# The gamma step of the experts' rows, in three of four batches, moved from VectorE to GpSimd

## The chip, the cores and the metric

One core of a Trainium2 chip runs the whole program. The metric is the device time of one execution in microseconds; the kernel before has three runs, and their median counts. Engines: PE is TensorE, DVE is VectorE, ACT is ScalarE, POOL is GpSimd, SP is SyncE, which here only issues DMAs.

## The reference

A decoder layer over x of shape (4, 512, 256): causal self attention with rotary embedding (16 heads of 16), cross attention on a context of (4, 512, 192), and a mixture of 8 experts with top-1 routing. The change touches the input of the last part:

```python
x = x + _L0_ffn_ref(_layernorm(x), ...)

# in _L0_ffn_ref
tokens = inputs.reshape(-1, H)
residual = tokens
tokens = _layer_norm(tokens, ln_gamma, ln_beta)      # second normalisation
logits = tokens @ gate_weight.T
top1 = jnp.argmax(logits, axis=-1)
dispatch = dispatch.at[top1, slot].add(tokens * keep[:, None])
h = gelu(einsum('ech,ehi->eci', dispatch, wi)); expert_out = einsum('eci,eih->ech', h, wo)
out = residual + weight[:, None] * expert_out[top1, slot]
```

The row is normalised twice, so the second normalisation is a further factor per row, `scale2`; then gamma multiplies and beta is added per column.

## The kernel before

A batch is 512 rows, T = 4 tiles of 128 rows by 256 columns. The attention is cut into eight segments (`SEGMENTS`), (0, b) for self and (1, b) for cross attention of batch b, in the order (0,0) (0,1) (0,2) (1,0) (0,3) (1,1) (1,2) (1,3), each of four jobs (four heads each) of 16 slots. In every slot TensorE makes scores (L760, three PSUM banks, VectorE takes row maxima at L1053) and transposed scores (L780, two banks, ScalarE exponentiates at L624), and the values product (L796).

All other work is put into slots as "fills" by `add_fills`: for instance `("lny", b)` is a first normalisation, `("qc", b)` and `("kc", b)` project queries and keys, `("vc", b)` the values. The output of `qc` and `kc` is split into bfloat16 parts, written to DRAM by SP (L442) and loaded again as stacks of heads, `qst` and `kst` (L418, L420), four loads for each half of the heads. The fills of the expert input of batch b stand in the segment after (1, b):

- `("fin", b)`, parts 0 to 6, at slots 14 to 20 behind the start of the segment's third job. VectorE computes statistics, both factors (`rstd2`, and `scale2` at L1164 and L1165), and in parts 4 and 5 the normalised rows `xn` (L1012, four tiles). In part 6 VectorE forms `tok = xn * scale2 * gamma` (L1173), GpSimd adds beta (L592) tile by tile and then forms `xn + xb`, the residual, in place (L595), and SP stores that as `resid` (L466).
- `("tT", b)`: TensorE transposes `tok` (L741), four tiles for each of two halves, each behind its `tok_ready`; ScalarE moves the result to `xnT` (L617).
- `("logit", b)`: gate product; VectorE finds the maximum (L1088 and on).
- `("rank", b)`: slot numbers (L1115 to L1129), then GpSimd scatters the rows of `tok` to DRAM (L600).

Every engine runs its instructions in program order: the list `walk()`, that is slot by slot with the fills behind their slot. SP does too: the store of `resid` waits for `res_ready`, and whatever SP has to issue after it waits with it. For batches 0 and 1 that is the loads of the next segment's `kst`, for which `stack_next()` is called four slots after `fin`'s last part. TensorE's first score of a segment waits for the first half of both stacks.

After the last segment come the experts: loads of slots from DRAM, products with split weights, gathers, and the output.

Of the kernel before, what the change touches and what calls it, by code (L numbers as in the profile page):

```python
# [10 lines left out]
ALU = mybir.AluOpType  # L11
# [3 lines left out]
B, S, D = 4, 512, 256  # L15
DC = 192
H, HD = 16, 16
E, I, CAP = 8, 1024, 512
N_TOK = B * S
T = S // P  # L20
# [157 lines left out]
def build(nc, x, ctxT, consts, constb, ones, wqkv, wo, xwq, xwkv, xwo, bq, bk, rows5, gateT, wi, wo_e, out):  # L178
    cnt = Counts()
# [5 lines left out]
    with ExitStack() as stack:  # L185
        def sb(name, shape, dt=F32):
            return stack.enter_context(nc.sbuf_tensor(name, shape, dt))

        def sem(name):
            return stack.enter_context(nc.semaphore(name))  # L190
# [28 lines left out]
        bv_sb, gam_sb, bet_sb = (rows_sb[:, n, :] for n in (2, 3, 4))  # L219
        gate_sb = sb("gate_sb", [P, C, E])  # L220

        xn = [sb("xn0", [P, T, D]), sb("xn1", [P, T, D])]
        tok = sb("tok", [P, T, D])
# [11 lines left out]
        scale2 = sb("scale2", [P, T])  # L235
# [48 lines left out]
        def v_rows(p, t0, t1):  # L284
            return V[p][:, t0:t1, 0:H * VS].rearrange("p t (h d) -> p t h d", d=VS)
# [15 lines left out]
        d_cst, d_w, d_ctx, d_out, d_zero = (sem(n) for n in ("d_cst", "d_w", "d_ctx", "d_out", "d_zero"))  # L301
# [5 lines left out]
        xn_ready = sem("xn_ready")  # L307
# [12 lines left out]
        pv_full, pv_moved = sem("pv_full"), sem("pv_moved")  # L320
        res_ready, d_res = sem("res_ready"), [sem(f"d_res{b}") for b in range(B)]
        tokg_ready, tok_ready = sem("tokg_ready"), sem("tok_ready")
        ez_ready, oh_ready = sem("ez_ready"), sem("oh_ready")
        idx_ready, d_scat = sem("idx_ready"), sem("d_scat")
        chain = sem("chain")
# [9 lines left out]
        def wait(eng, s, value):  # L335

            if value > 0:
                eng.wait_ge(s, value)
# [36 lines left out]
        def moved(eng, *names):  # L375

            for n in (0, 1):
                wait(eng, ring_moved[n], max([cnt.ring[name] // 2 + 1 for name in names if cnt.ring[name] % 2 == n], default=0))
# [172 lines left out]
        @block.gpsimd  # L551
        def _(pool):
            pool.memset(onesb[:, :], 1.0).then_inc(c_ready, 1)
            pool.memset(count[:, :], 0.0).then_inc(c_ready, 1)
            pool.memset(tok[:, :, :], 0.0).then_inc(z_ready, 1)
            for p in range(2):
                pool.memset(v_rows(p, 0, T)[:, :, :, HD:VS], 1.0).then_inc(v_ready, 1)
                pool.memset(V[p][:, :, H * VS:VW], 1.0).then_inc(v_ready, 1)

            def add_bias(a, b):  # L560

                f = ("lnx", "lny")[a], b
                pool.wait_ge(xn_ready, (cnt.norm[f] + 1) * T)
                pool.wait_ge(d_w, 16 * 8)
                for t in range(T):
                    ins = pool.tensor_tensor(xb[b][:, t, :], xb[b][:, t, :], bo_sb[a], ALU.add)  # L566
                ins.then_inc(bias_ready, 1)

            def fill(f, n):
                kind, b = f[0:2]  # L570
                if kind == "lnx" and n == 5 and b > 0:
                    add_bias(0, b)
                if f == ("v", 0) and n == 1:
                    add_bias(0, 0)
                if kind == "lny" and n == 5:
                    add_bias(1, b)
                if kind == "qk":
                    moved(pool, f + (n,))
                    pool.tensor_tensor(rot[:, n, :], rot[:, n, :], rs[:, n % 2, :], ALU.add).then_inc(rot_ready, 1)
                if kind in SPLIT_KINDS and n > 0:  # L580
                    k = cnt.split[f + (n - 1,)]
                    pool.wait_ge(mid_ready, k + 1)
                    pool.tensor_tensor(part(f, n - 1, 2), rem32[:, k % 2, :], part(f, n - 1, 1), ALU.subtract).then_inc(lo_ready, 1)  # L583
                if f == ("fin", B - 1) and n == 0:
                    for k in (0, 1):
                        pool.wait_ge(w_hi_ready, k + 1)
                        weights_low(pool, 0, k, wi_lo_ready)
                if kind == "fin" and n == 6:

                    for t in range(T):  # L590
                        pool.wait_ge(tokg_ready, b * T + t + 1)
                        pool.tensor_tensor(tok[:, t, :], tok[:, t, :], bet_sb, ALU.add).then_inc(tok_ready, 1)  # L592

                    k = cnt.norm[f] % 2
                    pool.tensor_tensor(xn[k][:, :, :], xn[k][:, :, :], xb[b][:, :, :], ALU.add).then_inc(res_ready, 1)  # L595
                if kind == "rank":
                    pool.wait_ge(idx_ready, b + 1)
                    pool.wait_ge(d_zero, 16 * E)
                    for t in range(T):
                        pool.indirect_dma_start(disp[:, :], bass.IndirectOffsetOnAxis(ap=sidx[:, t:t + 1], axis=0),  # L600
                                                tok[:, t, :], None).then_inc(d_scat, 16)

            for w in walk():
                if w[0] == "fill":
                    fill(*w[1:])
            for par in range(2):
                wait_credit(pool, d_y[par], 8 * E)
            for n in range(16):
                pool.indirect_dma_start(yg[:, n, :], None, ydram[:, :],  # L609
                                        bass.IndirectOffsetOnAxis(ap=gidx[:, n // T, n % T:n % T + 1], axis=0)).then_inc(d_yg[n], 16)  # L610
# [347 lines left out]
        def _(dve):  # L958
# [176 lines left out]
            def fill(f, n):  # L1135
                kind, b = f[0:2]
                if kind == "lnx" and n == 0:
                    dve.wait_ge(d_x[b], 16)
                if kind in ("lnx", "lny"):
                    norm_part(f, n)  # L1140
                if kind == "qk":
                    dve.wait_ge(d_cst, 48)
                    rope(f, n)
                if kind == "kc":
                    dve.wait_ge(d_w, 16 * 8)
                if kind in SPLIT_KINDS and n < PARTS_OF[kind] - 1:
                    split(f, n)
                if kind == "vc":
                    full(dve, f + (n,))
                    src = bank(f + (n,)).rearrange("p (t h d) -> p t h d", t=2, h=H)  # L1150
                    for i in range(2):
                        ins = dve.tensor_tensor(v_rows(PAR[1, b], 2 * n + i, 2 * n + i + 1)[:, 0, :, 0:HD], src[:, i, :, :],
                                                bv_sb.rearrange("p (h d) -> p h d", h=H), ALU.add)
                    moves(ins, f + (n,))
                if kind == "o":
                    dve.wait_ge(bias_ready, cnt.bias[("lnx", "lny")[f[2]], b] + 1)
                    full(dve, f + (n,))
                    rows = xb[b][:, 2 * n:2 * n + 2, :]
                    moves(dve.tensor_tensor(rows, bank(f + (n,)).rearrange("p (t d) -> p t d", t=2), rows, ALU.add), f + (n,))
                    moved(dve, f + (n,))  # L1160
                if kind == "fin" and n < 6:
                    norm_part(f, n)
                    if n == 3:
                        link(dve.tensor_tensor(scale2[:, :], var2[:, 0, :], rstd2[:, 0, :], ALU.mult))  # L1164
                        link(dve.tensor_tensor(scale2[:, :], scale2[:, :], rstd2[:, 1, :], ALU.mult))  # L1165
                if kind == "fin" and n == 6:
                    dve.wait_ge(d_w, 16 * 8)
                    if b == 0:
                        dve.wait_ge(d_zero, 16 * E)
                    dve.wait_ge(xn_ready, (cnt.norm[f] + 1) * T)  # L1170
                    wait(dve, d_scat, b * (16 * T))
                    for t in range(T):
                        dve.scalar_tensor_tensor(out=tok[:, t, :], in0=xn[cnt.norm[f] % 2][:, t, :], scalar=scale2[:, t:t + 1], in1=gam_sb,  # L1173
                                                 op0=ALU.mult, op1=ALU.mult).then_inc(tokg_ready, 1)
                if kind == "logit":
                    if b == B - 1:
                        dve.wait_ge(tok_ready, B * T)
                        for k in (2, 3):
                            dve.wait_ge(w_hi_ready, k + 1)
                            weights_low(dve, 0, k, wo_lo_ready)  # L1180
                    route_logits(f)
                if kind == "rank":
                    route_ranks(f)
# [4 lines left out]
            for f, n in AHEAD:  # L1188
                fill(f, n)
# [109 lines left out]
```

## Time and profile before

| | us |
|---|---|
| median of three runs | 853.38 |
| lowest, highest | 849.54, 857.49 |
| the profiled execution | 857.4 |
| its span, first to last instruction | 855.4 |
| TensorE busy | 700.7 |
| VectorE busy | 551.6 |
| ScalarE busy | 416.8 |
| GpSimd busy | 140.3 |
| mean granted clock of TensorE | 0.906 |

The rows further down are read like this: a row of the timeline has the start, the length, the engine, the line of the kernel, the operation, what it writes and reads, and in brackets how long the engine was idle before it and what ended that. Neighbouring instructions of one line are merged (x4 is four of them, and the length is that of all). Times are us from the start of the span. An engine named with q (SPq, ACTq) issues a DMA; the row is the issue, not the transfer.

### The profile page before, as it was taken

What the parts mean: (1) busy time and instruction counts of PE and PEld (TensorE: products, weight loads), DVE (VectorE), ACT (ScalarE), POOL (GpSimd) and SP (SyncE); (2) the same over time, 40 slices, a digit from 0 to 9 for tenths busy, and PEclk for the clock granted to TensorE, in tenths of its full rate; (3) what the DMA queues carried; (4) which work ended last, traced back from release to release, by engine and by line L of the source; (5) the groups of instructions that cost most, each with busy time, mean ns of one, the idle gap of its engine ahead of it and who ended that gap; (6) DMA issues with size and microseconds to landing.
All of it is one profiled execution on the core that took longest, in us unless ns stands there. A gap on an engine that the chain in (4) does not pass through costs nothing. (4 is left out here: it accounts for less than half of the span.)

```text
span 855.4 us, 12616 instructions
## 1 busy us (share of the span) xinstructions
PE 700.7 (82%) x4360; PEld 392.6 (46%) x4361; DVE 551.6 (64%) x1338; ACT 416.8 (49%) x848; POOL 140.3 (16%) x145
## 2 busy tenths in 40 slices
PE   5578889989989999987999897889786369999950
PEld 2334445545533433553343233423223268998940
DVE  4387667675688776578867868777732536576543
ACT  1206436545543666433655564466363056586530
POOL 2432022011112201133010111300212400000015
PEclk9779999989979999988999898999797569999985
DMA  9564912921920560456066016740000155285276
GB/s 234 146 122 90 169 41 81 177 66 54 148 41 2 107 117 1 80 111 101 1 113 130 2 37 112 154 168 0 26 26 0 44 204 180 116 285 189 116 243 223
DMA packets 63854, 90.99 MB, mean 106 GB/s; under 512 B 7156, under 2 KB 54772, under 8 KB 61236
## 3 DMA queue, kind: packets, MB, share of 16 engines
q1 hardware_dynamic: 60216, 85.82, 41.4%
q0 software_dynamic: 1536, 4.20, 1.5%
q8 instruction: 32, 0.52, 0.3%
q10 hardware_dynamic: 2048, 0.27, 0.2%
q14 instruction: 22, 0.18, 0.1%
HBM read 62.74 MB, written 27.26 MB: 105 GB/s over the span
## 5 line engine op out<-in xcount | busy, mean ns | idle before, releaser
L1053 DVE TENSOR_REDUCE mx<-ps 128x1 f32<-128x512 f32 (+3 forms) x512 | 282.8, 585 | 135.5 <-PE ps L763 70.2
L624 ACT ACTIVATE prob<-ps 128x512 f32<-128x512 f32 (+3 forms) x512 | 250.4, 519 | 230.6 <-PE ps L782 125.3
L780 PE MATMUL ps<-qst,kst 98*128 98x512 bf16 (+3 forms) x512 | 180.8, 357 | 29.9 <-ACT prob L624 20.8
L760 PE MATMUL ps<-kst,qst 96*128 96x512 bf16 (+3 forms) x512 | 176.6, 360 | 32.0 <-DVE mx L1053 24.2
L780 PEld LDWEIGHTS ps<-qst,kst 98*128 98x128 bf16 x512 | 50.4, 99 | 178.9 <-ACT prob L624 117.1
L796 PE MATMUL ps<-prob,v 128*32 128x512 f32 (+3 forms) x1024 | 122.4, 552 | 4.7 <-ACT pv_sb L691 3.5
L760 PEld LDWEIGHTS ps<-kst,qst 96*128 96x128 bf16 x512 | 52.3, 102 | 69.4 <-DVE mx L1053 39.8
L583 POOL TENSOR_TENSOR parts<-rem,parts 128x512 bf16<-128x512 f32 x32 | 36.9, 1156 | 207.7 <-ACT parts L644 207.7
L782 PE MATMUL ps<-cstb 128*128 128x128 bf16 x256 | 58.3, 228 | 0.0
L763 PE MATMUL ps<-cstb 128*128 128x128 bf16 x256 | 58.1, 229 | 0.0
L746 PE MATMUL ps<-wqkv_sb,xnT 128*128 128x512 f32 (+1 forms) x128 | 50.1, 534 | 2.9 <-issue 1.4
L1220 DVE TENSOR_TENSOR h_lo<-h_all,h_hi 128x256 fp32r<-128x256 f32 (+1 forms) x64 | 31.5, 491 | 32.3 <-ACT h_all L710 32.1
L709 ACT ACTIVATE h_hi<-ps 128x256 fp32r<-128x256 f32 (+1 forms) x64 | 29.3, 458 | 38.0 <-PE ps L915 37.7
L566 POOL TENSOR_TENSOR xb<-xb,rows_sb 128x256 f32<-128x256 f32 x32 | 22.2, 724 | 148.8 <-DVE xn L1012 148.8
L937 PE MATMUL ps<-w_hi,h_hi 128*128 128x256 f32 x160 | 45.9, 287 | 0.7
L915 PE MATMUL ps<-x_hi,w_hi 128*128 128x256 f32 (+1 forms) x128 | 41.7, 326 | 5.0 <-issue 2.8
L937 PE MATMUL ps<-w_lo,h_hi 128*128 128x256 f32 x160 | 45.3, 283 | 0.0
L937 PE MATMUL ps<-w_hi,h_lo 128*128 128x256 f32 x160 | 45.3, 283 | 0.0
L356 DVE TENSOR_TENSOR w_lo<-w_raw,w_hi 128x1024 fp32r<-128x1024 f32 x34 | 43.5, 1281 | 1.3 <-POOL tok L592 1.3
L796 PEld LDWEIGHTS ps<-prob,v 128*32 128x32 f32 x1024 | 20.6, 110 | 45.8 <-issue 24.6
L915 PE MATMUL ps<-x_lo,w_hi 128*128 128x256 f32 (+1 forms) x128 | 40.3, 315 | 0.0
L915 PE MATMUL ps<-x_hi,w_lo 128*128 128x256 f32 (+1 forms) x128 | 40.2, 314 | 0.0
(124 smaller groups left out, 1019.5 us busy)
## 6 DMA issues: line engine op xcount, KB each, us to landing
spill<-parts SPq DMA_DIRECT2D x32, 384.0 KB, 2.9
w_raw<-in_wi SPq DMA_DIRECT2D x10, 1024.0 KB, 6.2
w_raw<-in_wo_e SPq DMA_DIRECT2D x10, 1024.0 KB, 8.5
qst<-spill SPq DMA_DIRECT2D x15, 384.0 KB, 5.4
qst<-spill SPq DMA_DIRECT2D x45, 128.0 KB, 6.3
kst<-spill SPq DMA_DIRECT2D x15, 384.0 KB, 7.8
kst<-spill SPq DMA_DIRECT2D x45, 128.0 KB, 8.4
dsp<-disp SPq DMA_DIRECT2D x11, 512.0 KB, 7.5
```

Source lines behind the costliest of these rows:

```text
L356: eng.tensor_tensor(w_lo[:, par, q], w_raw[:, par, q], w_hi[:, par, q].bitcast(F32), ALU.subtract).then_inc(ready, 1)
L583: pool.tensor_tensor(part(f, n - 1, 2), rem32[:, k % 2, :], part(f, n - 1, 1), ALU.subtract).then_inc(lo_ready, 1)
L624: act.activation(prob[:, kt, h, q0:S], e_bank[n % N_E][:, q0:S], ACT.Exp, scale=SCALE).then_inc(e_done, 1)
L746: mm = pe.matmul(dst, lhsT(c), rhs(c), start=(c == 0), stop=(c == n_chunks - 1))
L760: mm = pe.matmul(dst[:, o:o + w], qst[p][0:SROWS, h, qt * P:(qt + 1) * P], kst[p][0:SROWS, h, 0:w], start=True, stop=True)
L763: mm = pe.matmul(dst[:, o + w - P:o + w], identb, maskqb, start=False, stop=True, skip_group_check=True)
L780: mm = pe.matmul(dst[:, q0:S], kst[p][0:XROWS, h, kt * P:(kt + 1) * P], qst[p][0:XROWS, h, q0:S], start=True, stop=True)
L782: mm = pe.matmul(dst[:, q0:q0 + P], identb, maskkb, start=False, stop=True, skip_group_check=True)
L796: mm = pe.matmul(pv_bank[32 * hh:32 * hh + 32, q0:S], V[PAR[a, b]][:, kt, VS * (GH * g + hh):VS * (GH * g + hh) + 2 * HD], prob[:, kt, hh, ...
L915: mm = pe.matmul(dst, lhsT(c), rhs(c), start=(k == 1), stop=(k == 3 * chunks))
L937: mm = pe.matmul(r_bank[half][:, i * D:(i + 1) * D], lhs[:, n, q], wo_of(rhs, par)[:, n, :], start=(n == 0 and i == 0 and k == 0), stop=(n ...
L1053: i = dve.tensor_reduce(mx[:, JOBS.index(j) % 2, hh, qt:qt + 1], s_bank[k % N_S][:, o:o + w], AX_X, ALU.max)
```

## The change

For batches 0, 1 and 2 GpSimd does the gamma step, in two passes: `tensor_scalar` multiplies the four tiles of `xn` by `scale2` into `tok`, then `tensor_tensor` multiplies them by gamma in place, and then come the beta adds as before. Each pass waits, tile by tile, for the one before (`tokg_ready`, and the new semaphore `gam_ready`). GpSimd takes over the waits on the loaded rows (`d_w`), the cleared slots (`d_zero`), the normalised rows (`xn_ready`) and the scatter of the batch before (`d_scat`). VectorE keeps its waits, and the gamma step of batch 3 alone.

```diff
--- before.py
+++ after.py
@@ -320,6 +320,7 @@
         pv_full, pv_moved = sem("pv_full"), sem("pv_moved")
         res_ready, d_res = sem("res_ready"), [sem(f"d_res{b}") for b in range(B)]
         tokg_ready, tok_ready = sem("tokg_ready"), sem("tok_ready")
+        gam_ready = sem("gam_ready")
         ez_ready, oh_ready = sem("ez_ready"), sem("oh_ready")
         idx_ready, d_scat = sem("idx_ready"), sem("d_scat")
         chain = sem("chain")
@@ -587,7 +588,19 @@
                         weights_low(pool, 0, k, wi_lo_ready)
                 if kind == "fin" and n == 6:
 
+                    if b < B - 1:
+                        pool.wait_ge(d_w, 16 * 8)
+                        pool.wait_ge(d_zero, 16 * E)
+                        pool.wait_ge(xn_ready, (cnt.norm[f] + 1) * T)
+                        wait(pool, d_scat, b * (16 * T))
+                        for t in range(T):
+                            pool.tensor_scalar(tok[:, t, :], xn[cnt.norm[f] % 2][:, t, :], scale2[:, t:t + 1], None, ALU.mult).then_inc(tokg_ready, 1)
+                        for t in range(T):
+                            pool.wait_ge(tokg_ready, b * T + t + 1)
+                            pool.tensor_tensor(tok[:, t, :], tok[:, t, :], gam_sb, ALU.mult).then_inc(gam_ready, 1)
                     for t in range(T):
+                        if b < B - 1:
+                            pool.wait_ge(gam_ready, b * T + t + 1)
                         pool.wait_ge(tokg_ready, b * T + t + 1)
                         pool.tensor_tensor(tok[:, t, :], tok[:, t, :], bet_sb, ALU.add).then_inc(tok_ready, 1)
 
@@ -1169,7 +1182,7 @@
                         dve.wait_ge(d_zero, 16 * E)
                     dve.wait_ge(xn_ready, (cnt.norm[f] + 1) * T)
                     wait(dve, d_scat, b * (16 * T))
-                    for t in range(T):
+                    for t in range(T if b == B - 1 else 0):
                         dve.scalar_tensor_tensor(out=tok[:, t, :], in0=xn[cnt.norm[f] % 2][:, t, :], scalar=scale2[:, t:t + 1], in1=gam_sb,
                                                  op0=ALU.mult, op1=ALU.mult).then_inc(tokg_ready, 1)
                 if kind == "logit":
```

## Rows read from the trace of the kernel before

**Rows 1.** the page: the span, and busy time, share and instructions of each engine

```profile
span 855.4 us, 12616 instructions
...
PE 700.7 (82%) x4360; PEld 392.6 (46%) x4361; DVE 551.6 (64%) x1338; ACT 416.8 (49%) x848; POOL 140.3 (16%) x145
```

**Rows 2.** timeline, batch 0: start, length, engine, line, operation, [idle before and its releaser]

```profile
373.31 0.73 DVE L1012 TENSOR_SCALAR xn<-xb,mv,rstd 128x256 f32<-128x256 f32 x2
...
374.18 2.61 DVE L1173 SCALAR_TENSOR_TENSOR tok<-xn,scale,rows_sb 128x256 f32<-128x256 f32 x4
...
374.75 3.31 POOL L592 TENSOR_TENSOR tok<-tok,rows_sb 128x256 f32<-128x256 f32 x4 [4.67 <-DVE tok L1173]
...
380.39 0.37 SPq L466 DMA_DIRECT2D resid<-xn  x1
380.46 0.69 DVE L1053 TENSOR_REDUCE mx<-ps 128x1 f32<-128x512 f32 x1 [1.41 <-PE ps L763]
...
389.75 0.38 PE L760 MATMUL ps<-kst,qst 96*128 96x512 bf16 x1 [0.74 <-issue]
```

**Rows 3.** L420, batch 0's fourth stack load: duration in ns, start, time to landing

```profile
L420 SPq DMA_DIRECT2D kst<-spill x1: 431/431/431, 382.9 to 382.9; - x1
...
DMA to landing us min/median/max: 6.7/6.7/6.7
```

**Rows 4.** timeline, batch 1

```profile
531.35 0.72 DVE L1012 TENSOR_SCALAR xn<-xb,mv,rstd 128x256 f32<-128x256 f32 x2
...
532.73 1.65 DVE L1173 SCALAR_TENSOR_TENSOR tok<-xn,scale,rows_sb 128x256 f32<-128x256 f32 x4
...
533.27 3.75 POOL L592 TENSOR_TENSOR tok<-tok,rows_sb 128x256 f32<-128x256 f32 x4 [7.04 <-DVE tok L1173]
...
539.36 0.37 SPq L466 DMA_DIRECT2D resid<-xn  x1
...
548.74 0.38 PE L760 MATMUL ps<-kst,qst 96*128 96x512 bf16 x1 [1.47 <-issue]
```

**Rows 5.** L420, third and fourth stack load of batch 1

```profile
L420 SPq DMA_DIRECT2D kst<-spill x2: 431/453/475, 541.4 to 541.9; - x2
...
DMA to landing us min/median/max: 6.3/6.5/6.7
```

**Rows 6.** timeline, batch 2

```profile
606.62 0.72 DVE L1012 TENSOR_SCALAR xn<-xb,mv,rstd 128x256 f32<-128x256 f32 x2
...
608.54 3.74 POOL L592 TENSOR_TENSOR tok<-tok,rows_sb 128x256 f32<-128x256 f32 x4 [51.62 <-DVE tok L1173]
...
610.30 0.39 PE L760 MATMUL ps<-kst,qst 96*128 96x512 bf16 x1 [0.42 <-DVE mx L1053]
...
612.92 0.69 DVE L1053 TENSOR_REDUCE mx<-ps 128x1 f32<-128x512 f32 x1 [0.88 <-PE ps L760]
```

**Rows 7.** waits of TensorE, 300 to 660 us: total us, times, longest

```profile
PE ps L760 <- DVE mx L1053: 17.0, 16, 2.1
...
PE ps L741 <- POOL tok L592: 0.7, 2, 0.4
```

**Rows 8.** GpSimd by line (ns min/median/max, starts), its timeline, its memsets by form

```profile
L566 POOL TENSOR_TENSOR xb<-xb,rows_sb x32: 716/722/740, 33.4 to 477.9; 128x256 f32<-128x256 f32 x32
...
L592 POOL TENSOR_TENSOR tok<-tok,rows_sb x16: 716/812/1697, 374.7 to 668.5; 128x256 f32<-128x256 f32 x16
...
403.85 2.77 POOL L566 TENSOR_TENSOR xb<-xb,rows_sb 128x256 f32<-128x256 f32 x4 [5.65 <-DVE xn L1012]
...
L555 POOL MEMSET tok<- 128x1024 f32 x1 | 0.9, 948 | 0.0
L557 POOL MEMSET v<- 128x64 f32 x2 | 0.4, 202 | 0.0
```

**Rows 9.** the page: lines of the chain of work that ended last

```profile
PE ps L915 4%; PE ps L937 3%; POOL kst L609 1%; ACT h_all L710 1%; ACT h_hi L709 1%; DVE x_lo L1207 1%; ACT w_hi L649 1%; PE ps L900 1%; ACT x_hi L699 1%; DMA kst<-ydram,gidx 1%; DMA dsp<-disp 0%; PE ps L746 0%; DMA ydram<-yb 0%; POOL disp L600 0%; POOL tok L592 0%
```

**Rows 10.** windows: us, busy of PE, PEld, DVE, ACT, POOL, clock, DMA, GB/s

```profile
380.00:385.00 5.00, 5.00 (x34) 3.15 (x32) 2.54 (x6) 2.36 (x6) 0.36 (x1) 0.59 0.73 179
```


## The prediction

> **What bounds the kernel now.** I read the page first: its engine line gives TensorE 82% of the span, VectorE 64%, GpSimd 16% [rows 1]. That looks like an invitation to give GpSimd work. But a share over the whole span says nothing of the places that the change touches, which are three stretches of about 10 us each, so I went on to the timeline around each of the three calls of `("fin", b)`, part 6, for b = 0, 1, 2. There the reader should follow one handover: the last two `xn` tiles (L1012), the gamma step on VectorE (L1173, four tiles), the beta adds on GpSimd (L592, four tiles), the residual add on GpSimd (L595), and then two consumers. The first is TensorE, which transposes `tok` in its own program order (L741 with `tok`). The second is SP, which waits for the residual add before it issues the `resid` store (L466), and has the loads of the next segment's key stack `kst` (L418, L420) queued behind that store.
>
> For batches 0 and 1 the second consumer is the tight one. In batch 0 SP issues `resid` at 380.39, as soon as the residual add is done (it runs straight behind the beta adds, which end at 374.75 + 3.31 = 378.06), and eight stack loads follow [rows 2]. The fourth of them, the last that the first two head groups need, is issued at 382.9 and takes 6.7 us to land, so 389.6 [rows 3]; the next segment's first score runs at 389.75 after 0.74 us of idle TensorE that the trace puts down to "issue" [rows 2]. Batch 1 has the same picture: beta adds to 533.27 + 3.75 = 537.02, `resid` at 539.36 [rows 4], the fourth load at 541.9, with the longer of the two landings there, 6.7, at 548.6 [rows 5], the first score at 548.74 after 1.47 us of idle [rows 4]. In both, the landing and the start of the score differ by under 0.2 us, so I take the stack load to be what ends that wait, although the waits view does not name it. There is no slack, then: these loads start when GpSimd's residual add ends. Batch 2 has no segment with new stacks behind it; there TensorE waits for the beta adds directly, in the middle of the transposes (0.7 us in two waits, the only ones of L741 on L592 before 660 us) [rows 7].
>
> **What the change removes.** VectorE loses twelve L1173 instructions: 2.61 us in batch 0 and 1.65 us in batch 1 [rows 2, 4], and as much in batch 2, 5.9 us in all. What is worth having of that? After each group VectorE works off the score maxima that have piled up and is soon idle, waiting for TensorE: 1.41 us before 380.46 in batch 0 and 0.88 us before 612.92 in batch 2 [rows 2, 6]. So it catches up before the point where the GpSimd chain is delivered, and the 5.9 us are mostly idle time won on an engine that then waits anyway. TensorE does wait for the maxima (17.0 us between 300 and 660 us, [rows 7]); just ahead of batch 2's transposes 0.42 us of it follows the gamma step [rows 6], but TensorE then stands in front of the `tok` transposes, which come later still. I credit nothing, and keep up to 2 us as the other end.
>
> **What it adds, and where.** GpSimd gets four `tensor_scalar` and four `tensor_tensor` per batch, ahead of the four adds that are there. Its chain can start when the last `xn` tile is done instead of one gamma tile later.
>
> - One `tensor_tensor` of 128x256 takes 716 ns at least in L592 and 722 ns as the median of L566; four of them in a row take 2.77 us, 0.69 each [rows 8]. Eight: 5.54 us.
> - One `tensor_scalar` of 128x256 on GpSimd is not in the trace. From below: the memsets, with no input, take 202 ns for 64 columns and 948 ns for 1024 [rows 8], which puts 256 columns at 0.35 us. From above: the two-input form at 0.72 us. It is a one-input pass, between the two; I take 0.5 us, four 2.0 us.
> - The four beta adds now take 3.31, 3.75 and 3.74 us instead of 2.77. They run beside VectorE's gamma tiles: one add takes up to 1.7 us, and in batch 0 it is the gamma tiles that stretch, to 2.61 us from 1.65 [rows 2, 4, 6, 8]. With the gamma step gone from VectorE that loss goes too, and the price of 0.69 for all eight contains this gain.
> - The added waits on `tokg_ready` and `gam_ready` stand behind work that ended three instructions before; I cost them at nothing. If each cost 0.1 us it would be under 1 us in a batch. The waits on `d_w`, `d_zero` and `d_scat` were met long before.
>
> The Trainium skill (GPSIMD Engine Reference, Specifications) says that GpSimd shares its SBUF interfaces with VectorE, with contention when a VectorE instruction has two SBUF inputs. The stretched adds beside L1173 agree.
>
> Now the times. Batch 0: last `xn` at 373.31 + 0.73 = 374.04 [rows 2], start 374.14 (the gap of 0.1 us is that of L1173 to L592), plus 2.0 and 5.54 gives 381.7 for the last beta tile, against 378.06 before: 3.6 us late. Batch 1: last `xn` at 532.07 [rows 4], so 532.17 + 7.54 = 539.7 against 537.02: 2.7 late. Batch 2: last `xn` at 607.34 [rows 6], so 607.44 + 7.54 = 615.0 against 608.54 + 3.74 = 612.28: 2.7 late. Sum 9.0 us. With 0.35 and 0.72 for the `tensor_scalar` each batch moves by -0.6 and +0.9, so 7.2 and 11.7 us.
>
> The same skill (GPSIMD Engine Reference, Engine selection) keeps elementwise work on VectorE and calls GpSimd about twice as slow with two inputs and roughly at line rate with one. With VectorE's own one-input price of 0.37 us (L1012, two in 0.73) as that line rate, an estimate by that page would be 7.4 us in place of 9.0.
>
> **Where the lateness goes.** The residual add is moved whole behind the chain, and with it `resid` and the stack loads. So batch 0's first score of the next segment moves by 3.6 us and batch 1's by 2.7 us. TensorE also stalls earlier, at the first `tok` transpose (the last tile of `tok` comes at 381.7 and 539.7), but that stall lies inside the shift of the later wait and is not added. In batch 2 the transposes themselves are 2.7 us late. TensorE, ScalarE and VectorE then starve together: they hand scores over through three and two banks, and each runs its program in order, so nothing works ahead. Behind the attention the chain of waits has matmuls, the expert steps, the scatter (L600), the beta adds (L592, the last batch's, which keeps VectorE's gamma step) and the gathers in it [rows 9], all behind TensorE's order, and no load of weights, so it shifts whole. Longer idle may also cost clock: after holes in TensorE's work before 376 us the granted clock was 0.59 in 380 to 385 us, with TensorE busy throughout [rows 10]. I put this at 0 to 3 us, and it stands against the up to 2 us above.
>
> So the forecast is +9.0 us. The profiled execution would go from 857.4 (span 855.4, [rows 1]) to 866.4. It is 4 us above the median of 853.38; from that median the forecast is 862.4 us.
>
> **Rivals.**
>
> - *Absorbed.* The stacks land late, but TensorE and VectorE win part back: VectorE has work waiting when it gets air (ranks and norms between 390 and 402 us, where TensorE waits for maxima). For: the 17.0 us of such waits in 300 to 660 us [rows 7]. Against: that work follows the first maximum in program order, so the wait doesn't advance it. A third of the sum might go: about +3 to +6 us, 858 us.
> - *Other side, faster.* VectorE's gamma step is what holds TensorE back, and its 5.9 us come back whole: 847.5 us. This needs GpSimd's chain to end no later than before. In batches 1 and 2 it begins 1.1 us earlier and saves 1.0 us of contention, so the eight new instructions may cost 2.1 us together, 0.26 us each, or 0.14 us in batch 0 (0.6 us earlier, 0.5 us of contention). A two-input pass takes 0.72 [rows 8]. Half of the eight are of that kind, so only a gain on VectorE that no row shows would open this case.
> - *Dearer.* The `tensor_scalar` with a per-partition factor costs more than a two-input pass, or the TensorE clock falls in each of the three holes: +13 to +18 us, about 868 us. At 1.0 us the sum is 9.0 + 12 x 0.5 = 15 us. For: nothing in the trace bounds this form from above for certain. Against: one input is less to read than two.
>
> **How the numbers follow.** Chances: forecast (+7 to +12) 0.52, absorbed 0.26, dearer 0.15, faster 0.07. The range leaves out the faster case and the far end of the dearer one, and allows for the runs' own spread of about 4 us: 855.5 to 870. A change under 1% (8.5 us) is about what a measurement of this kernel can't tell from none. The forecast lies close to that line, 0.36 of its 0.52 above it. Slower by over 1%: 0.36 of the forecast, 0.02 of the absorbed case and 0.15 of the dearer, 0.53. Faster by over 1%: 0.05 of the faster case. Within 1%: the rest, 0.42.
>
> **What would show it.** In the profile after: GpSimd's `tensor_scalar` at 0.35 to 0.72 us; the twelve new adds at 0.69 to 0.72 with none at 1.7; the residual add ending 3.6, 2.7 and 2.7 us later counted from the last `xn` tile's old position; a wait of TensorE at the first score behind batches 0 and 1 that has grown, and one on GpSimd at the `tok` transposes. VectorE's busy time should fall by 5.9 us and its idle time grow by more. The prediction is wrong if the stack loads go out at the old distance, if they land late and the score doesn't wait, or if the `tensor_scalar` is off its bounds.

## The result and the profile after

| | before | after |
|---|---|---|
| median, us | 855.43 (4 runs) | 867.89 (4 runs) |
| lowest to highest | 849.54 to 858.0 | 866.21 to 872.56 |
| profiled execution, us | 857.4 | 872.56 |
| its span | 855.4 | 870.5 |
| mean granted clock | 0.906 | 0.893 |

The ratio is 1.0182, 95% interval 1.0142 to 1.0222: slower. The forecast was +9.0 us; the medians are 12.5 us apart, and the ratio on 855 us makes 15.6, so the size of the loss is known to some 3 us. (Both medians have one or more executions beside the ones that were shown with the forecast, so before is 855.43 here and not 853.38.)

The page after, against [rows 1]:

```profile
span 870.5 us, 12648 instructions
...
PE 710.0 (82%) x4360; PEld 394.2 (45%) x4361; DVE 546.3 (63%) x1326; ACT 417.4 (48%) x848; POOL 157.0 (18%) x169
```

VectorE is busy 5.3 us less, GpSimd 16.7 us more, and the span is 15.1 us longer. These totals can't say why; the three handovers can. Timeline of the changed kernel in batch 0, against [rows 2]; its lines are numbered 13 higher (L1025 is L1012 of before, L773 is L760, L754 is L741, L605 is L592) or 1 higher in SP's part (L467 is L466):

```profile
378.93 0.73 DVE L1025 TENSOR_SCALAR xn<-xb,mv,rstd 128x256 f32<-128x256 f32 x2
...
379.86 3.63 POOL L597 TENSOR_SCALAR tok<-xn,scale 128x256 f32<-128x256 f32 x4 [4.20 <-DVE xn L1025]
...
383.47 2.75 POOL L600 TENSOR_TENSOR tok<-tok,rows_sb 128x256 f32<-128x256 f32 x4
386.19 2.75 POOL L605 TENSOR_TENSOR tok<-tok,rows_sb 128x256 f32<-128x256 f32 x4
...
387.05 1.07 PE L754 MATMUL ps<-cst,tok 128*128 128x128 f32 x2 [3.25 <-POOL tok L605]
...
390.05 0.69 DVE L1066 TENSOR_REDUCE mx<-ps 128x1 f32<-128x512 f32 x1 [7.84 <-PE ps L776]
...
391.28 0.37 SPq L467 DMA_DIRECT2D resid<-xn  x1
...
400.56 0.58 PE L773 MATMUL ps<-kst,qst 96*128 96x512 bf16 x1 [1.78 <-issue]
```

And the fourth stack load (L421), against [rows 3]:

```profile
L421 SPq DMA_DIRECT2D kst<-spill x1: 430/430/430, 393.8 to 393.8; - x1
...
DMA to landing us min/median/max: 6.7/6.7/6.7
```

First, what no edit explains: the last pair of `xn` tiles is at 378.93, 5.6 us later than the 373.31 of [rows 2], before anything that the change touches has run. In this execution the granted clock was lower early on (0.77 in the first 60 us and 0.91 up to 140 us, against 0.83 and 0.98 before), so I count from this pair. From its end at 379.66 the chain starts after 0.20 us, is then `tensor_scalar` 3.63, gamma 2.75, beta 2.75, and ends at 388.94, 9.3 us behind the pair; before it was 378.06 - 374.04 = 4.0 us. So `tok` is 5.3 us late. TensorE stands 3.25 us in front of the first transpose, VectorE is idle 7.84 us (it was 1.41), SP issues `resid` at 391.28 and the fourth load lands at 393.8 + 6.7 = 400.5. The first score starts at 400.56, which is 10.8 us later than at 389.75, 5.2 of it since the `xn` pair.

Batch 1, timeline and the fourth load, against [rows 4, 5]:

```profile
541.05 0.72 DVE L1025 TENSOR_SCALAR xn<-xb,mv,rstd 128x256 f32<-128x256 f32 x2
...
542.04 3.63 POOL L597 TENSOR_SCALAR tok<-xn,scale 128x256 f32<-128x256 f32 x4 [6.11 <-DVE xn L1025]
...
548.38 2.76 POOL L605 TENSOR_TENSOR tok<-tok,rows_sb 128x256 f32<-128x256 f32 x4
...
549.24 0.30 PE L754 MATMUL ps<-cst,tok 128*128 128x128 f32 x1 [0.95 <-POOL tok L605]
...
553.48 0.37 SPq L467 DMA_DIRECT2D resid<-xn  x1
...
562.78 0.38 PE L773 MATMUL ps<-kst,qst 96*128 96x512 bf16 x1 [0.65 <-issue]
```

```profile
L421 SPq DMA_DIRECT2D kst<-spill x1: 430/430/430, 556.0 to 556.0; - x1
```

The chain ends at 551.14, 9.4 us behind the last `xn` tile at 541.77; before it was 5.0. That is 4.4 us late. Issued at 556.0, and with the 6.7 us that this load took too, the last load that is needed lands at 562.7, and the score starts at 562.78. Batch 2, against [rows 6]:

```profile
621.80 0.72 DVE L1025 TENSOR_SCALAR xn<-xb,mv,rstd 128x256 f32<-128x256 f32 x2
...
622.78 3.63 POOL L597 TENSOR_SCALAR tok<-xn,scale 128x256 f32<-128x256 f32 x4 [51.51 <-DVE xn L1025]
...
629.11 2.75 POOL L605 TENSOR_TENSOR tok<-tok,rows_sb 128x256 f32<-128x256 f32 x4
...
629.97 1.07 PE L754 MATMUL ps<-cst,tok 128*128 128x128 f32 x2 [3.98 <-POOL tok L605]
...
632.86 0.69 DVE L1066 TENSOR_REDUCE mx<-ps 128x1 f32<-128x512 f32 x1 [6.40 <-PE ps L773]
```

The chain ends 9.3 us behind 622.52, where it was 4.9: 4.4 us late, and here it is TensorE's wait of 3.98 us at the transposes, with VectorE idle 6.40 us (it was 0.88).

The waits of TensorE over the attention's second half, against [rows 7] (us in total, times, longest):

```profile
PE ps L773 <- DVE mx L1066: 16.0, 13, 2.2
...
PE ps L754 <- POOL tok L605: 9.8, 10, 4.0
...
PE ps L773 <- issue: 2.4, 2, 1.8
```

The waits on GpSimd in front of the transposes of `tok` went from 0.7 to 9.8 us. Those on the maxima fell from 17.0 to 16.0. That is not VectorE's relief: in the last experiment, where VectorE keeps its gamma step, they are 16.1.

Last, the tail. At the end of the attention the changed execution is 18.4 us behind, at the last normalisation only 14.3. Rows of before and then of after, from the last move of the values product to the last `xn`:

```profile
646.24 0.60 ACT L691 ACTIVATE pv_sb<-ps 128x512 f32<-128x512 f32 x1 [1.18 <-PE ps L796]
...
651.61 6.43 PE L746 MATMUL ps<-xwo_sb,attT 128*128 128x256 f32 x16 [0.78 <-ACT attT L617]
...
663.91 1.39 DVE L1012 TENSOR_SCALAR xn<-xb,mv,rstd 128x256 f32<-128x256 f32 x4
```

```profile
664.59 0.60 ACT L704 ACTIVATE pv_sb<-ps 128x512 f32<-128x512 f32 x1 [1.18 <-PE ps L809]
...
668.68 3.69 PE L759 MATMUL ps<-xwo_sb,attT 128*128 128x256 f32 x16 [0.83 <-ACT attT L630]
...
678.23 1.38 DVE L1025 TENSOR_SCALAR xn<-xb,mv,rstd 128x256 f32<-128x256 f32 x4
```

The sixteen matmuls of the output projection took 6.43 us in the one execution and 3.69 us in the other. The kernels are the same there; the granted clock over them was 0.56 in the first case, mostly the lower of the two levels, and 1.00 in the second. So the 15.1 us of span are made of 5.6 us ahead of the change, 12.7 us from batch 0's `xn` pair to the end of the attention, 4.0 us less in the tail, and 0.8 us behind it. The 12.7 us are 4.1 up to batch 1's `xn` pair, 5.5 up to batch 2's and 3.2 behind that, and they agree with the difference of the medians. They come from one execution of each kernel, and such a stretch is good to 2 or 3 us only: in the kernel with the change in batch 0 alone (below) the stretch from batch 1's pair to batch 2's, which is as before there, took 77.8 us against 75.3.

In the stretches with the holes the granted clock was lower than before. From the last `xn` pair to the next segment's first score it was 0.68 in batch 0 and 0.79 in batch 1, against 0.79 and 0.92 before, and for the 94 matmuls of that stretch in batch 1 TensorE was busy 19.2 us instead of 15.9. In these two places that time lies ahead of a wait for a load and is hidden by it. Over whole executions it may not be hidden: the four of the changed kernel had mean clocks of 0.893 to 0.904, and 67 of the kernel before (those of the experiments) 0.898 to 0.925. At a mean clock of 0.900 the changed kernel has 866.58 and 869.2 us, and the kernel before 857.29, 858.77 and 858.97: 8 to 12 us apart at the same clock (not all on one chip). What is above that goes with the lower clock; no run shows which of the two, holes or clock, is the cause of the other.

### The profile page after: what moved, and what is told of

The parts are those of the page before. It is cut to its first block and busy times, and to the rows that moved or that the text cites. A ratio compares the mean times of both kernels' runs of the same rounds, so it can differ in the third digit from the quotient of the medians.

```text
span 870.5 us, 12648 instructions
## 1 busy us (share of the span) xinstructions
PE 710.0 (82%) x4360; PEld 394.2 (45%) x4361; DVE 546.3 (63%) x1326; ACT 417.4 (48%) x848; POOL 157.0 (18%) x169
## 5 line engine op out<-in xcount | busy, mean ns | idle before, releaser
L773 PE MATMUL ps<-kst,qst 96*128 96x512 bf16 (+3 forms) x512 | 180.2, 367 | 31.0 <-DVE mx L1066 23.6
L793 PE MATMUL ps<-qst,kst 98*128 98x512 bf16 (+3 forms) x512 | 183.7, 363 | 26.5 <-ACT prob L637 19.8
L773 PEld LDWEIGHTS ps<-kst,qst 96*128 96x128 bf16 x512 | 53.3, 104 | 70.0 <-DVE mx L1066 38.8
L759 PE MATMUL ps<-wqkv_sb,xnT 128*128 128x512 f32 (+1 forms) x128 | 52.4, 553 | 2.9 <-issue 1.4
L630 ACT ACTIVATE xnT<-ps 128x512 f32<-128x512 f32 x24 | 14.4, 598 | 60.5 <-PE ps L754 60.5
L622 POOL DMA_INDIRECT kst<-ydram,gidx x16 | 15.6, 973 | 149.9 <-DMA ydram<-yb 145.3
```

The costliest lines, as they stand in the source:

```text
L759: mm = pe.matmul(dst, lhsT(c), rhs(c), start=(c == 0), stop=(c == n_chunks - 1))
L773: mm = pe.matmul(dst[:, o:o + w], qst[p][0:SROWS, h, qt * P:(qt + 1) * P], kst[p][0:SROWS, h, 0:w], start=True, stop=True)
L793: mm = pe.matmul(dst[:, q0:S], kst[p][0:XROWS, h, kt * P:(kt + 1) * P], qst[p][0:XROWS, h, q0:S], start=True, stop=True)
```

## The experiments

All ratios are against the kernel before on the same chip, where its medians were 854.29 us (broadcast, constant, gamma left out, batch 0 alone), 852.56 (the store of `resid` moved, and the first two kernels with both moves) and 854.31 (batch 2 alone, both moves with the broadcast, the later transposes alone, VectorE keeps its step). A point is 1% of the time, 8.5 us. The ratio is estimated from all executions and is not the quotient of the two medians; where the two give different sizes, both stand here.

### The price of the first pass: broadcast and constant

The miss is in plain sight: the `tensor_scalar` took 0.91 us a tile. What makes it dear, the form or the factor per partition?

```diff
-pool.tensor_scalar(tok[:, t, :], xn[..][:, t, :], scale2[:, t:t + 1], None, ALU.mult)
+pool.tensor_tensor(tok[:, t, :], xn[..][:, t, :], scale2[:, t:t + 1].to_broadcast([P, D]), ALU.mult)   # broadcast
+pool.tensor_scalar(tok[:, t, :], xn[..][:, t, :], 1.0, None, ALU.mult)                                 # constant
```

> GpSimd's first pass is a tensor_tensor of xn with scale2 broadcast along the row, in place of the tensor_scalar that took 0.91 us a tile. Theory (the price of the form carries the miss): the pass goes to 0.72 us a tile, the chain in each batch gets 0.8 us shorter, about 2.3 us less than the changed kernel, still +11 to +12 us on the kernel before. Rival (price is set by a per-partition operand, whatever the form): the pass stays at 0.9 us or is slower, and the time is that of the changed kernel.

> The tensor_scalar multiplies by the constant 1.0 instead of scale2, so the scaling is left out of the result for batches 0 to 2. Theory: the read of a factor per partition is what makes 0.91 us; with a constant the tile costs 0.35 to 0.5 us. Rival: the form itself costs 0.9 us.

The pass by form (busy us, mean ns of one), in the changed kernel, with the broadcast, and with the constant:

```profile
L597 POOL TENSOR_SCALAR tok<-xn,scale 128x256 f32<-128x256 f32 x12 | 10.9, 916 | 61.8 <-DVE xn L1025 61.8
```

```profile
L597 POOL TENSOR_TENSOR tok<-xn,scale 128x256 f32<-128x256 f32 x12 | 7.0, 612 | 61.5 <-DVE xn L1025 61.5
```

```profile
L597 POOL TENSOR_SCALAR tok<-xn 128x256 f32<-128x256 f32 x12 | 9.9, 844 | 60.6 <-DVE xn L1025 60.6
```

The form is dear: with a constant it is still 0.84 us, so the factor accounts for 0.07. The `tensor_tensor` with scale2 broadcast takes 0.61 us, less than the 0.71 of one with two full inputs. My expectation had 0.72 for it, and 0.35 to 0.5 for the constant; both missed, the second by far. The broadcast kernel measured 862.53 us, ratio 1.0116 (1.0067 to 1.0165); the chain is 3.6 us shorter in all, and the ratio fell by 0.66 points, 5.6 us (4.2 by the medians), with intervals that overlap. The constant one was run once, 861.93 us, which is no measure of a difference.

### The chain's length: the gamma pass left out

```diff
-for t in range(T):
-    pool.wait_ge(tokg_ready, b * T + t + 1)
-    pool.tensor_tensor(tok[:, t, :], tok[:, t, :], gam_sb, ALU.mult).then_inc(gam_ready, 1)
 for t in range(T):
-    if b < B - 1:
-        pool.wait_ge(gam_ready, b * T + t + 1)
```

> GpSimd's gamma pass is left out in batches 0 to 2 (the rows are scaled but not multiplied by gamma), 2.75 us less in each chain. Theory (the chain's length passes through one to one): 8 us less than the changed kernel, +5 to +7 us on the kernel before. Rival (the handover of work between engines, not the chain's length, costs the time): less than 4 us won.

859.25 us against 854.29, ratio 1.0056 (1.0032 to 1.0081), +4.9 us. It is 1.26 points or 10.8 us under the changed kernel (7.5 by the medians), for 8.2 us of chain. The chain's length passes through, about one to one; of the 14.1 us of lateness 5.9 are left here, and the kernel is 4.9 us slower, so the handover as such costs nothing that shows.

### One batch at a time

```diff
-if b < B - 1:
+if b == 0:      # batch 0 alone; b == 2 for batch 2 alone
```

> The change in batch 0 alone; batches 1 and 2 as before. Theory (lateness of each batch adds up): the last beta add 5.3 us later than before counted from the last xn tile, the first score of the next segment 5.3 us late, total +4 to +6 us. Rival (VectorE wins it back, or one batch's lateness is absorbed downstream): under +2 us.

> The change in batch 2 alone, where no stack loads follow. Theory (TensorE's stall at the tok transposes alone carries it): the last beta add is 4.4 us later than before, TensorE waits about 4 us more for GpSimd there, total +3 to +5 us. Rival (only the stack loads cost): under +1 us.

Batch 0 alone: 858.0 us, ratio 1.0042 (1.0011 to 1.0073), +3.6 us. Batch 2 alone: 857.44 us, ratio 1.0046 (1.0011 to 1.0081), +3.9 us. The first is a little under what I expected, the second inside it. Batch 1 alone was not run; by subtraction 6 to 8 us are left for it, with 4.4 us of lateness. In batch 2 no stack load is involved, and the wait at the transposes is the one of the full change:

```profile
611.75 1.06 PE L754 MATMUL ps<-cst,tok 128*128 128x128 f32 x2 [3.99 <-POOL tok L605]
```

So the transposes alone cost, where no loads follow. With batch 0 alone the last beta add is 5.3 us late, as expected, and so is the fourth load (issued at 388.7, landed at 395.2). But in the profiled execution, the slowest of the ten (863.76 us), the first score starts later still, at 396.39, with no idle time before it and 6.2 us late counted from the `xn` pair: TensorE ran at a granted clock of 0.55 from the pair to the score, was busy 18.4 us of 22.6, and reached it after the load had landed. There the slow clock, and not the load, ended last.

### Who waits: the store of resid behind the stack loads

```diff
-if kind == "fin" and n == PARTS_OF["fin"] - 1:
+if kind == "tT" and n == 1:
     sp.wait_ge(res_ready, b + 1)
     sp.dma_start(resid[b]..., xn[cnt.norm["fin", b] % 2][:, :, :])
```

> The changed kernel, with the store of resid issued by SP after the next segment's stack loads instead of ahead of them, so the loads no longer wait for the residual add. Theory (in batches 0 and 1 the score waits for the stack loads): the idle before the first score (1.78 us behind batch 0) goes; what is left is TensorE's stall at the tok transposes; 2 to 4 us less than the changed kernel. Rival (the 'issue' idle is not the loads): same time, the idle stays.

> The same move of the store of resid in the kernel before. Theory: the 0.74 and 1.47 us of idle before the first scores go, -1 to -2 us. Rival: no change, and the idle stays.

In the changed kernel: 863.62 us, ratio 1.0129 (1.0079 to 1.0178), 0.53 points or 4.5 us less (1.4 by the medians), around the expected 2 to 4, with intervals that overlap. In the kernel before: 851.3 us, ratio 0.9988 (0.9957 to 1.0019), no gain that can be told from none; the expected 1 to 2 us lie inside the interval. In both the idle "issue" ahead of the first scores is gone from the waits, which confirms that it was the stack loads. Most of the loss is still there, 1.29 points of 1.82: with the loads out of the way the same lateness of `tok` holds TensorE at the transposes. What stays around batch 0:

```profile
PE ps L754 <- POOL tok L605: 4.1, 4, 3.5
PE ps L773 <- DVE mx L1066: 3.8, 3, 1.8
```

### Cover for the chain

Here the fills themselves are moved, so that `tok` is wanted some 4 to 5 us later. With the store of resid behind the loads, in both kernels:

```diff
-put(at + 3, 8, ("tT", b), 2)
-put(at + 3, 12, ("logit", b))
-put(at + 3, 15, ("rank", b))
+put(at + 3, 12, ("tT", b), 1)
+put(at + 3, 15, ("logit", b))
+put(at + 4, 3, ("rank", b))
```

> As the changed kernel with the store of resid behind the stack loads, and in addition the transposes of tok at slots 12 and 13 instead of 8 and 10, the gate product at 15, the ranks three slots into the next job. Theory (the whole loss is lateness of tok and of the stack loads): with four slots of cover, some 4 to 5 us, TensorE no longer waits for GpSimd, and the time comes back to that of the kernel before, within 3 us. Rival (moving the work to GpSimd costs something by itself, through the shared ports or the clock): it stays 5 us or more above.

> The kernel before with both moves (store of resid behind the loads, transposes, gate product and ranks later). Theory: gains the 2.2 us of idle before the first scores and the 0.7 us of waits on the beta adds, -2 to -4 us; VectorE's 5.9 us for the gamma step, which this version has and the changed one with the same moves has not, are worth up to 2 us. Rival (VectorE's relief is worth its 5.9 us once the lateness is covered): the changed kernel with the same moves is 4 us or more faster than this one.

The changed kernel with both moves: 849.16 us, ratio 0.9976 (0.9941 to 1.0012). It is level with the kernel before: the whole loss of 1.8% is gone. The kernel before with both: 846.19 us, ratio 0.9885 (0.9843 to 0.9927), which is 6.4 us less by the medians and 9.8 by the ratio, more than the 2 to 4 us that I expected. The rival, that VectorE's relief pays once the lateness is covered, fails: the version that keeps VectorE's gamma step is the faster one. TensorE's waits in the covered, changed kernel between 350 and 640 us say in part why it is behind:

```profile
PE ps L773 <- DVE mx L1066: 18.5, 12, 4.1
...
PE ps L754 <- POOL tok L605: 3.6, 8, 1.2
```

The cover was short of the chain in two batches, 3.6 us of waits on GpSimd in all, against a distance of 3.0 us by the medians or 7.8 by the ratios. With the cheaper first pass of the broadcast that remainder should go:

> The changed kernel with the store of resid behind the stack loads, the transposes, gate product and ranks later, and GpSimd's first pass as a tensor_tensor with scale2 broadcast (0.61 us a tile instead of 0.91). Theory: the chain is 1.2 us shorter a batch, so the 2.2 and 1.4 us that TensorE still waits for GpSimd in batches 0 and 2 with the tensor_scalar go; 0 to 3 us under the version without this, level with the kernel before with the same moves. Rival (the relief of VectorE pays once the lateness is covered): 4 us or more under the kernel before with the same moves.

843.93 us, ratio 0.9897 (0.9839 to 0.9955). The waits on GpSimd in front of the transposes are gone from the list. Those on the maxima, here and in the covered kernel before:

```profile
PE ps L773 <- DVE mx L1066: 18.0, 12, 4.1
```

```profile
PE ps L760 <- DVE mx L1053: 18.0, 12, 4.1
```

The two covered versions are level, 0.9897 and 0.9885, as far as intervals of half a point can tell. Both are faster than the kernel before and the changed kernel. The step from 0.9976 is 6.7 us, and I expected 0 to 3; the waits that went account for 3.6 of it, and the rest stays open.

> The kernel before with the transposes, gate product and ranks later, and the store of resid where it was. Theory: the move of the transposes gives most of what both moves gave (1.15%), the first scores still wait for their stack loads; -4 to -8 us. Rival (the store behind the loads is what gave it): under -3 us.

853.12 us, ratio 0.9999 (0.9967 to 1.0032). This expectation was wrong. I had most of the gain in the later transposes. With them alone TensorE is early at the next segment's first score and waits there instead:

```profile
390.74 0.58 PE L760 MATMUL ps<-kst,qst 96*128 96x512 bf16 x1 [4.69 <-issue]
```

The 4.69 us were 0.74 in [rows 2]. The score starts 16.3 us behind the `xn` pair, and it was 16.4: the load decides. Not all of the 4.69 us are the moved fills. From the `xn` pair up to that wait TensorE ran at a granted clock of 1.00 and was busy 9.6 us with 85 matmuls; in the kernel before, up to its wait, it had a clock of 0.78 and was busy 13.0 us with 94.

Neither move alone gives a gain that can be told from none (0.9988, 0.9999), and both together give 1.15%. That the loads hide what the later transposes win is shown by the 4.69 us. Where the whole gain of both comes from is not shown: from batch 0's `xn` pair to the last move of the values product the traces have 272.9 us for the kernel before and for the later transposes alone, 266.6 for the store alone, and 268.3 for both. Part of it goes with the clock: four of the ten executions with both moves took 838.1 to 841.5 us at mean clocks of 0.920 to 0.926, the other six 845.5 to 850.0 at 0.911 to 0.919.

### VectorE keeps its step

```diff
+if b < B - 1:
+    for t in range(T):
+        dve.scalar_tensor_tensor(out=spare[:, t, :], in0=xn[..][:, t, :], scalar=scale2[:, t:t + 1], in1=gam_sb, ...)
```

> The changed kernel, but VectorE also still does its gamma step of batches 0 to 2, into a tile that nothing reads. Theory (VectorE's relief is worth nothing): the work lies in VectorE's idle time, and where it has two SBUF inputs beside GpSimd's passes it stretches them by up to 1 us a batch; the time is that of the changed kernel to 3 us above it. Rival (the relief pays part of the loss back): 4 to 6 us slower than the changed kernel, with the score maxima later and TensorE waiting longer for them.

871.38 us, ratio 1.0217 (1.0148 to 1.0287), 0.35 points or 3 us above the changed kernel (4.6 by the medians), with intervals that overlap. The time alone can't tell the upper edge of the first theory from the rival; the trace can. (GpSimd's residual add waits for the kept step too, which ended over 7 us before.) VectorE's kept step, and GpSimd's first pass in batches 0, 1 and 2:

```profile
L1191 DVE SCALAR_TENSOR_TENSOR spare<-xn,scale,rows_sb x12: 462/466/696, 373.1 to 619.4; 128x256 f32<-128x256 f32 x12
```

```profile
373.20 4.03 POOL L599 TENSOR_SCALAR tok<-xn,scale 128x256 f32<-128x256 f32 x4 [4.18 <-DVE xn L1029]
...
536.42 4.63 POOL L599 TENSOR_SCALAR tok<-xn,scale 128x256 f32<-128x256 f32 x4 [6.11 <-DVE xn L1029]
...
617.80 4.63 POOL L599 TENSOR_SCALAR tok<-xn,scale 128x256 f32<-128x256 f32 x4 [51.58 <-DVE xn L1029]
```

The first pass was 3.63 us in each; so the chains grew by 0.4, 1.0 and 1.0 us, 2.4 us in all, with VectorE's four instructions with two SBUF inputs beside it (in batch 0 it is those that stretch, to 2.11 us from 1.65). TensorE's waits on the maxima around the three batches were 3.6, 5.1 and 4.2 us, against 3.6, 5.1 and 4.1 in the changed kernel, so the rival's mechanism is absent. VectorE's time for the step itself cost nothing that can be seen.

## Why the prediction was right and wrong

- *What bounds.* Right in the two traces: the stack loads start when GpSimd's residual add ends, and the first score of the next segment starts when they land, 400.5 and 400.56, 562.7 and 562.78. Moving the store behind the loads took that wait away. But the loads are not the whole path: without them 1.29 points of the 1.82 stayed, as the transposes wait for the same chain; and at a clock of 0.55 (batch 0 alone) TensorE itself was later than the load.
- *What is removed.* Right that it is worth next to nothing. VectorE's idle time ahead of the catch-up point went from 1.41 to 7.84 us and from 0.88 to 6.40; waits on the maxima are 16.0 us without VectorE's step and 16.1 with it; with cover for the chain, the two placements are level.
- *The price of the `tensor_scalar`: wrong, and this is the step that failed.* I put a one-input pass between the memset (0.35 us) and the two-input form (0.72) and took 0.5. It measured 0.913 us, outside the bounds, 0.905 us from one to the next. "One input is less to read than two" was the argument. The runs show that the form outweighs the number of inputs: with a constant, and so one input alone, it is still 0.84 us, more than the 0.71 of a `tensor_tensor` of the same size with two full inputs. The missing 0.4 us a tile are 1.6 us a batch, 4.9 us of the 5.1 by which the lateness was under-forecast. The Trainium skill (GPSIMD Engine Reference, Engine selection) calls one-input work on GpSimd roughly line rate. This trace does not agree, with 0.913 us against 0.37 on VectorE; the estimate from the page, 7.4 us, was further off still, and the measurement decides.
- *The price of the eight adds.* Right: 2.75 to 2.77 us for four, none stretched. In [rows 2, 4, 6] they took 3.31, 3.75 and 3.74.
- *The three latenesses.* Foreseen 3.6, 2.7 and 2.7 us; measured 5.3, 4.4 and 4.4, together 14.1. With 0.905 in place of 0.5 the same working gives 3.62 us for the pass and 5.2, 4.3 and 4.3. The 0.1 us that is left in each is the start of the chain, 0.20 to 0.27 us behind the `xn` pair and not 0.1. Of the 14.1 us the trace has 12.7 net: about 1.2 are won back between batches 0 and 1, 1.1 more are lost between 1 and 2, and 1.2 are won back behind batch 2, each no more than what two executions differ by.
- *Moves whole.* Mostly right: one batch alone cost 3.6 us for 5.3 of lateness and 3.9 for 4.4, and leaving out 8.2 us of chain gave back 7.5 to 10.8 us.
- *The clock.* I had 0 to 3 us for it on the side of the loss, and left it out of the sum. With it the two profiled executions differ by more than that where the kernels are the same, 5.6 us ahead of the change and 4 us the other way in the tail (6.43 against 3.69 us for the same matmuls). In the stretches that changed it was lower, 0.68 and 0.79 against 0.79 and 0.92, and the changed kernel's executions have lower mean clocks. At the same mean clock 8 to 12 us of the loss stay, so only a few us can go with the clock; the runs do not say more.
- *Rivals.* The one that came true is "dearer", by the first of its two ways, a `tensor_scalar` that costs more than a two-input pass (0.91 against 0.71 us); the second, a lower clock behind the holes, is seen too, but not priced. I gave it 0.15, "for" being that nothing in the trace bounded the form from above. That sentence contradicts the upper bound of 0.72 in my sum, and should have weighed more.

## What to carry to other kernels

An engine that is 84% idle can still be the end of the chain: before work is handed to it, count what waits behind it, also through a DMA queue that issues in order. Price an operation that the trace lacks by its form and engine, and where no row has the form, leave the upper end open. Where one wait stands behind another, test them together: here neither move alone showed a gain, and both together gave 1.15%. And look at the granted clock beside every time: two executions of one kernel differ by it as much as many changes do.

## What was not expected of the hardware

- On GpSimd a `tensor_scalar` of 128x256 f32 takes 0.913 us with a factor per partition and 0.84 us with a constant; the same product as a `tensor_tensor` with the factor broadcast takes 0.61 us, and one with two full inputs 0.71.
- GpSimd's `tensor_scalar` too is stretched when VectorE instructions with two SBUF inputs run beside it: from 3.63 to 4.03 us for four in one batch and to 4.63 in the other two.
